# Attention by tiles of 128 queries with four heads in a bank, scores in column tiles, routing in parts of 4, 4, 4, 2 and 2 tiles

**Trace summary.** The page is one execution under the profiler, slowest core; times in us unless marked ns, Lnnn a source line. Parts: engine busy times, 40 slices in busy tenths (PEclk is TensorE's granted clock), DMA queues, the critical chain, the costliest instruction groups (busy, mean ns, idle before and its releaser), DMA issues.

```text
span 526.4 us, 7988 instructions
## 1 busy us (share of the span) xinstructions
PE 463.3 (88%) x2669; PEld 205.5 (39%) x2669; DVE 200.9 (38%) x745; ACT 326.3 (62%) x413; POOL 158.5 (30%) x188
## 2 busy tenths in 40 slices
PE   3849999999999999999999977665999999999464
PEld 1412222242322333223323233343777777776221
DVE  4730200027560165611457238510333334344025
ACT  2749999889899889998899934321323323333005
POOL 4000000000207402055001472470266656666600
PEclk9969999999999999999999988795999999999859
DMA  4377799600001100011000062004355656620082
GB/s 106 95 153 170 161 239 364 244 1 2 0 2 47 35 0 0 0 35 43 0 0 0 20 202 71 7 13 103 111 167 151 181 156 187 190 83 17 20 319 80
DMA packets 50230, 49.68 MB, mean 94 GB/s; under 512 B 6263, under 2 KB 42367, under 8 KB 50202
## 3 DMA queue, kind: packets, MB, share of 16 engines
q1 hardware_dynamic: 45594, 43.22, 28.8%
q0 software_dynamic: 4608, 6.11, 3.6%
HBM read 29.64 MB, written 22.82 MB: 100 GB/s over the span
## 4 chain that ended last, share of the span: by engine, by line
PE 76%; DVE 6%; issue 5%; DMA 4%; ACT 4%; POOL 3%; SPq 1%; POOLq 0%; ACTq 0%
PE banks L730 24%; PE banks L715 23%; PE banks L888 14%; PE banks L907 7%; POOL slots_dram L473 2%; PE banks L875 2%; ACT probs L564 2%; PE banks L765 1%; DMA probs<-routed_dram 1%; POOL routed_dram L482 1%; DMA kst<-ksplit 1%; PE banks L929 1%; PE banks L778 1%; DMA ksplit<-kparts 1%; PE banks L931 1%
## 5 line engine op out<-in xcount | busy, mean ns | idle before, releaser
L564 ACT ACTIVATE probs<-banks 128x1024 f32<-128x1024 f32 x256 | 248.4, 1021 | 28.4 <-PE banks L715 25.9
L715 PE MATMUL banks<-region,kst 75*128 (+1 forms) x512 | 138.8, 387 | 7.5 <-DMA kst<-ksplit 5.5
L730 PE MATMUL banks<-probs,vst 128*32 128x512 f32 x1024 | 137.2, 608 | 1.5 <-ACT probs L564 1.3
L482 POOL DMA_INDIRECT routed_dram<-region x80 | 78.2, 978 | 64.3 <-DVE region L1298 44.5
L715 PEld LDWEIGHTS banks<-region,kst 75*128 (+1 forms) x512 | 40.0, 98 | 143.6 <-issue 119.1
L473 POOL DMA_INDIRECT slots_dram<-rows,slot_u x64 | 62.8, 981 | 78.5 <-DVE slot_u L1236 60.2
L620 ACT ACTIVATE xnT<-banks 128x320 f32<-128x320 f32 x64 | 28.0, 437 | 83.3 <-PE banks L888 83.3
L888 PE MATMUL banks<-region 128*128 128x320 f32 x256 | 77.6, 447 | 1.8 <-ACT region L612 0.9
L1101 DVE COPY attT<-banks 128x512 f32<-128x512 f32 x16 | 11.1, 692 | 134.9 <-PE banks L730 134.9
L462 POOL COPY xfT<-xfTq 128x512 f32<-128x512 f32 x4 | 2.4, 609 | 189.2 <-DVE xfTq L1169 182.4
L888 PEld LDWEIGHTS banks<-region 128*128 128x128 f32 x256 | 46.9, 194 | 25.6 <-issue 10.6
(11 more groups left out here) (183 smaller groups left out, 347.5 us busy)
## 6 DMA issues: line engine op xcount, KB each, us to landing
slots_dram<-blank SPq DMA_DIRECT2D x16, 325.0 KB, 9.6
region<-slots_dram SPq DMA_DIRECT2D x32, 130.0 KB, 2.4
routed_dram<-zeros SPq DMA_DIRECT2D x16, 256.0 KB, 8.3
region<-L_ffn_wg_dram SPq DMA_DIRECT2D x16, 256.0 KB, 3.3
region<-L_ffn_wu_dram SPq DMA_DIRECT2D x16, 256.0 KB, 3.5
region<-L_ffn_wd_dram SPq DMA_DIRECT2D x16, 256.0 KB, 2.8
region<-qsplit SPq DMA_DIRECT2D x9, 384.0 KB
probs<-routed_dram SPq DMA_DIRECT2D x2, 1024.0 KB, 7.8
```

The costliest lines, as they stand in the source:

```text
L482: gp.indirect_dma_start(out=routed_dram[:, :], out_offset=bass.IndirectOffsetOnAxis(ap=yrow[:, k % XR, c:c + 1].bitcast(U32), axis=0), in_ ...
L564: sc.activation(probs[:, p % PBUFS, :], banks[:, s:s + 2, :].rearrange("p a n -> p (a n)"), ACT.Exp, scale=SCALE).then_inc(exp_done, 1)
L715: last = te.matmul(banks[:, 2 * ring_of(p) + j, :], kst[:, ds((q // 2) * (2 * GROUPS * CH) + (kt // CT * GROUPS + g) * CH + kt % CT * P, P ...
L730: mm = te.matmul(banks[32 * hh:32 * hh + VW, PV_BANK, :], vst[:, g % 2, kt, :], probs[:, (p - 1 + hh // 2) % PBUFS, hh % 2 * CH:(hh % 2 + ...
```

**Timings so far.**

| what | value |
|---|---|
| median of 3 runs | 530.42 us |
| profiled execution, time | 528.15 us |
| profiled execution, span | 526.4 us |
| TensorE busy | 463.3 us (88%) |
| ScalarE busy | 326.3 us (62%) |
| VectorE busy | 200.9 us (38%) |
| GpSimd busy | 158.5 us (30%) |
| first and last score matmul start | 33.3 us, 304.3 us |
| first expert's transposes start | 360.73 us |

**Task.**

```python
x = x + _layernorm(attn(_layernorm(x)))            # x: (2, 1024, 128) float32
x = x + _layernorm(ffn(_layernorm(x)))

# attn: q 16 heads, k and v 4 heads repeated 4 times, head size 8
scores = jnp.einsum('bqhd,bkhd->bhqk', q, k) * SCALE
out = jnp.einsum('bhqk,bkhd->bqhd', softmax(scores), v).reshape(B, T, 128) @ Wo

# ffn over N = 2048 tokens
shared = silu(xf @ sg) * (xf @ su) @ sd
group_scores = l2norm(xf) @ l2norm(group_centroids).T      # best 4 of 8 groups
expert_scores = l2norm(xf) @ l2norm(expert_centroids).T + bias
top_scores, top_idx = top_k(masked, 4); gates = softmax(top_scores)
pos = cumsum(onehot(top_idx)) - 1; keep = pos < 320        # a token's place in its expert
h = silu(buf @ wg) * (buf @ wu); out_e = h @ wd            # 32 experts x 320 rows
routed = sum of out_e[expert, pos] * gate * keep
```

**Modification.** A pass of attention is now one tile of 128 queries: a score bank holds the four heads of one key group for that tile (4 x 128 columns), a pair covers two groups, and after two pairs the value matmuls of all four groups run side by side, with the values read straight from `vals`. Each score matmul is written as four, of 32 key columns each, into 32 partitions each. The loop over quarters is written out; routing goes in parts of 4, 4, 4, 2 and 2 tiles, and each tile is turned and divided by itself. The reads of queries go by tokens instead of by heads, and seven 512-column and eight 128-column matmuls whose results are unused are added on TensorE ahead of attention. GpSimd no longer copies the transposed rows; VectorE writes them to `xfT` directly. The diff, cut to its core (the routing functions are the same operations with `n` tiles instead of 4):

```diff
-QUARTERS = TOK // CH
-GP = KT * REP // 2
-PAIRS = GROUPS * GP
+SEG = KT * GROUPS // 2
+PAIRS = TILES * SEG
+PARTS = [(0, 4), (4, 4), (8, 4), (12, 2), (14, 2)]
+LAST = len(PARTS) - 1
 SBUFS, PBUFS = 3, 4
 QBUFS = 3
-PV_BANK, ROUTE_BANK = 6, 7
+PV_BANK, ROUTE_BANK, TAIL_BANK = 6, 7, 5
 V_BANK, K_BANK = 6, 7
...
-ROUTE_AT = [3, 5, 7, 9, 11, 13, 32, 36, 48]
-GATE_EXP = 46
-def ring_of(p):
-    return 1 if p == PAIRS - 1 else p % SBUFS
+def bank_of(k):
+    return TAIL_BANK if k == LAST else ROUTE_BANK
...
-            def read_q(c, heads, landed):
+            def read_q(c, tokens, landed):
                 sp.wait_ge(q_stored[c], 16)
                 for a in range(NPART):
-                    sp.dma_start(qst[a * PROD:(a + 1) * PROD, :].rearrange("p (h n) -> p h n", h=HEADS)[:, heads, c * CH:(c + 1) * CH],
-                                 qsplit.rearrange("(h d) c n -> (d c) h n", d=HD)[:, heads, c * CH:(c + 1) * CH]).then_inc(landed, 16)
+                    sp.dma_start(qst[a * PROD:(a + 1) * PROD, :].rearrange("p (h n) -> p h n", h=HEADS)[:, :, tokens],
+                                 qsplit.rearrange("(h d) c n -> (d c) h n", d=HD)[:, :, tokens]).then_inc(landed, 16)
...
-            read_q(0, slice(0, REP), q_first)
+            read_q(0, slice(0, P), q_first)
             write_k(0)
             read_k(0)
-            read_q(0, slice(REP, HEADS), q_stacked[0])
+            read_q(0, slice(P, CH), q_stacked[0])
             write_q(1)
-            read_q(1, slice(0, HEADS), q_stacked[1])
+            read_q(1, slice(1 * CH, 2 * CH), q_stacked[1])
...
+            gates_at = {7 * SEG + 2: 0, 11 * SEG + 2: 1, 14 * SEG + 1: 2, PAIRS - 1: 3}
+            for p in range(PAIRS):
+                act.wait_ge(scores_ready, p + 1)
+                s = 2 * (p % SBUFS)
+                sc.activation(probs[:, p % PBUFS, :], banks[:, s:s + 2, :].rearrange("p a n -> p (a n)"),
+                              ACT.Exp, scale=SCALE).then_inc(exp_done, 1)
+                if p in gates_at:
+                    gate(gates_at[p])
...
+            def idle_products(n, of, wide):
+                for _ in range(n):
+                    te.matmul(banks[:, 1, 0:wide], ident[:], of, start=True, stop=True)
+            idle_products(8, ident[:], P)
...
+            idle_products(2, xnT[:, 1, :], CH)
...
+            idle_products(1, xnT[:, 1, :], CH)
...
-            def score_pair(q, p):
-                g, kt, pr = p // GP, p % GP // 2, p % 2
+            def score_pair(p):
+                t, kt = p // SEG, p % SEG // 2
                 for j in range(2):
-                    last = te.matmul(banks[:, 2 * ring_of(p) + j, :],
-                                     kst[:, ds((q // 2) * (2 * GROUPS * CH) + (kt // CT * GROUPS + g) * CH + kt % CT * P, P)],
-                                     qst[:, ds((g * REP + 2 * pr + j) * TOK + q * CH, CH)],
-                                     start=True, stop=True)
+                    g = 2 * (p % 2) + j
+                    keys = (t // KT) * (2 * GROUPS * CH) + (kt // CT * GROUPS + g) * CH + kt % CT * P
+                    asked = qst.rearrange("r (h n) -> r h n", n=TOK)[:, g * REP:(g + 1) * REP, t * P:(t + 1) * P]
+                    for cg in range(P // VW):
+                        last = te.matmul(banks[cg * VW:(cg + 1) * VW, 2 * (p % SBUFS) + j, :].rearrange("p (h n) -> p h n", h=REP),
+                                         kst[:, keys + cg * VW:keys + (cg + 1) * VW], asked, start=True, stop=True)
                 last.then_inc(scores_ready, 1)
-            def weigh(q, p):
-                g, kt = p // GP, p % GP // 2
-                u = q * GROUPS + g
-                if kt == 0:
-                    pe.wait_ge(vst_ready, u + 1)
-                    if not (isinstance(u, int) and u == 0):
-                        pe.wait_ge(pv_taken, u)
-                for hh in range(REP):
-                    mm = te.matmul(banks[32 * hh:32 * hh + VW, PV_BANK, :], vst[:, g % 2, kt, :],
-                                   probs[:, (p - 1 + hh // 2) % PBUFS, hh % 2 * CH:(hh % 2 + 1) * CH],
+            def weigh(p):
+                t, kt = p // SEG, p % SEG // 2
+                if kt == 0 and t:
+                    pe.wait_ge(pv_taken, t)
+                for g in range(GROUPS):
+                    mm = te.matmul(banks[32 * g:32 * g + VW, PV_BANK, :], vals[:, g, (t // KT) * KT + kt, :],
+                                   probs[:, (p - 1 + g // 2) % PBUFS, g % 2 * CH:(g % 2 + 1) * CH],
                                    start=(kt == 0), stop=(kt == KT - 1))
                 if kt == KT - 1:
                     mm.then_inc(pv_ready, 1)
...
+            def turn(t, free, bank=ROUTE_BANK):
+                def step():
+                    pe.wait_ge(pv_taken, t + 1)
+                    if free:
+                        pe.wait_ge(*free)
+                    for hh in range(REP):
+                        last = te.transpose(banks[:, bank, hh * P:(hh + 1) * P], attT[:, t % CT, hh * P:(hh + 1) * P], ident[:])
+                    last.then_inc(attT_psum, 1)
+                return step
...
+            idle_products(4, xnT[:, 1, :], CH)
+            pe.wait_ge(values_ready, 1)
             pe.wait_ge(rows_set, 32)
             pe.wait_ge(k_stacked[0], N_STACK)
             pe.wait_ge(q_first, N_STACK)
@@ -823,12 +816,34 @@
                 pe.wait_ge(cent_loaded, 64)
                 pe.wait_ge(consts_ready, 14)
-            quarter(0, {8: [rest_of_first], 20: [centroids], PAIRS - 2: [ready_to_go_on]})
-            with te.Fori(1, QUARTERS) as q:
-                quarter(q, {p: [step] for p, step in zip(ROUTE_AT, routing(q - 1, lambda t: ROUTE_BANK))})
-            pe.wait_ge(exp_done, QUARTERS * PAIRS)
-            weigh(QUARTERS - 1, PAIRS - 1)
-            *before_norm, turn_normed, score, positions = routing(QUARTERS - 1, lambda t: [ROUTE_BANK, 0, 1, 2][t])
+            steps = {
+                (0, 12): rest_of_first,
+                (1, 6): centroids, (1, 11): turn(0, (centT_ready, 1)),
+                (2, 3): turn(1, (att_ready, 1)),
+                (3, 3): turn(2, (att_ready, 2)), (3, 12): ready_to_go_on,
+                (4, 3): turn(3, (att_ready, 3)), (4, 6): turn_back(0), (4, 9): project(0),
+                (5, 10): turn(4, (proj_taken, 1)),
+                (6, 1): turn_normed(0, (att_ready, 5)), (6, 3): score(0), (6, 7): turn(5, (scores_taken, 1)),
+                (7, 3): positions(0, (att_ready, 6)), (7, 7): turn(6, (pos_taken, 1)),
+                (8, 3): turn(7, (att_ready, 7)), (8, 6): turn_back(1), (8, 9): project(1),
+                (9, 10): turn(8, (proj_taken, 2)),
+                (10, 1): turn_normed(1, (att_ready, 9)), (10, 3): score(1), (10, 7): turn(9, (scores_taken, 2)),
+                (11, 3): positions(1, (att_ready, 10)), (11, 7): turn(10, (pos_taken, 2)),
+                (12, 2): turn(11, (att_ready, 11)), (12, 4): turn_back(2), (12, 6): project(2),
+                (13, 1): turn_normed(2, (proj_taken, 3)), (13, 3): score(2), (13, 7): turn(12, (scores_taken, 3)),
+                (14, 2): positions(2, (att_ready, 13)), (14, 6): turn(13, (pos_taken, 3)), (14, 8): turn_back(3), (14, 10): project(3),
+                (15, 2): turn_normed(3, (proj_taken, 4)), (15, 4): score(3), (15, 8): turn(14, (scores_taken, 4)),
+            }
+            for p in range(SBUFS):
+                score_pair(p)
+            for p in range(PAIRS):
+                pe.wait_ge(exp_done, p + 1)
+                if p % 2:
+                    weigh(p)
+                if p + SBUFS < PAIRS:
+                    score_pair(p + SBUFS)
+                if (p // SEG, p % SEG) in steps:
+                    steps[p // SEG, p % SEG]()
...
-            for step in before_norm:
-                step()
+            turn(15, None, TAIL_BANK)()
+            positions(3, (att_ready, 15))()
+            turn_back(LAST)()
+            project(LAST)()
             pe.wait_ge(shared_loaded, 48)
-            pe.wait_ge(xfT_kept, QUARTERS - 1)
             shared_up(0)
-            turn_normed()
-            score()
+            turn_normed(LAST, (proj_taken, LAST + 1))()
+            score(LAST)()
             shared_up(1)
             shared_down(0)
-            positions()
+            positions(LAST, (scores_taken, LAST + 1))()
             for c in range(1, CHUNKS):
                 if c + 1 < CHUNKS:
-                    if c + 1 == CHUNKS - 1:
-                        pe.wait_ge(xfT_kept, QUARTERS)
                     shared_up(c + 1)
...
-            def take(q, g):
-                dve.wait_ge(pv_ready, q * GROUPS + g + 1)
-                ve.tensor_copy(attT[:, g, :], banks[:, PV_BANK, :]).then_inc(pv_taken, 1)
...
+            def take(t):
+                dve.wait_ge(pv_ready, t + 1)
+                ve.tensor_copy(attT[:, t % CT, :], banks[:, PV_BANK, :]).then_inc(pv_taken, 1)
...
+            def divide(t, bank=ROUTE_BANK):
+                dve.wait_ge(attT_psum, t + 1)
```

(204 more changed lines are left out.)

240 lines of the change are left out of this document (68 added, 172 removed).

**Forecast.** The prediction took TensorE and ScalarE as nearly tied in plain attention, and serial scatters to follow it. It summed 530 - 13 (attention) - 11 (tail) = 506 us, range 495 to 521.

**Effect.** Change in run time: -4.5%.

The changed kernel takes 506.99 us (505.24 to 509.05, 4 runs) beside 531.38 us (528.37 to 532.52) for the kernel before: ratio 0.955, interval 0.949 to 0.961. The profiled execution took 505.24 us, with a span of 503.5 us, 22.9 us less than before.

What follows compares the result with a forecast made beforehand.

Steps and rivals of the forecast that it cites:

- 13 us in attention: Attention: 13 of the 25.9 us that ScalarE idles behind scores won back by faster rounds and three fewer loop restarts.
- 11 us in the tail: Between attention and the experts: fewer scatters, turns and VectorE element work, capped by the shared expert's matmuls at 11 us.
- eight scatters: Tail, GpSimd: the last part has 8 scatters instead of 16, saving 8 x 0.98 = 7.8 us.
- The way to the first scatter: Tail, ahead of the scatters: three turns and half of VectorE's element work go, about 5 us.
- cap the gain: Tail, TensorE: the shared expert's matmuls fill most of the time behind attention and limit the saving to 11 us.
- The score tiles overlap: Attention, TensorE: four 32-column score tiles run side by side as value matmuls do, gaining 0.1 to 0.2 us per round.
- The rival: Attention: score tiles overlap badly, 51 us more on TensorE, about 27 us net, time about 557 us; slower given 0.12.
- enough to hide most inserted work: Attention: TensorE's gain of 0.1 to 0.2 us per round hides most inserted routing work; 13 of 25.9 us counted.
- ScalarE alone would need 253 us: Attention: ScalarE's 256 exponentials at 0.989 us each take 253 us by themselves.
- two engines nearly tied: Plain attention: TensorE's matmuls repeat every 1.96 us or so, ScalarE takes 1.98 us for two exponentials.
- The idle products: Start of attention: unused matmuls raise the clock for the first scores, worth 1 us, which smaller query reads take back.
- smaller reads: Query reads: their smaller size takes back the 1 us that the idle products gain.

**Why the time fell as forecast, and where the steps were off.**

The forecast was 506 us and 506.99 us were measured, but the sum was 13 us in attention and 11 us in the tail, and the traces show 5.3 and 14.7, with 3.5 us more behind them. The total came out right partly by luck, since the errors cancel.

- **Main cause: the tail, with its small last part.** Of 22.9 us in the span, 14.7 lie between the last value matmuls and the experts, and 3.5 behind it, since TensorE no longer idles 9.7 us there and the experts start at 2.4 GHz. With the last four tiles put back into one part, the tail grew from 40.07 to 52.95 us and the wait for the scattered rows came back with 10.4 us. The whole kernel lost only 6.8 us by it (513.8 us), since attention became 9.0 us shorter: the small part is paid for with waits there, of which more below. The forecast had the mechanism of the tail and took 7.8 us for eight scatters from their busy time of 0.98 us; they start 1.28 us apart, so eight are 10.3 us. The way to the first scatter shrank from 29.1 to 23.6 us (5 us were forecast). The forecast also said that the shared expert's matmuls would cap the gain, at 11 us instead of 12.8. They do end last now, and take 1.3 us off. Where rows bind, the transposes start 6.2 us behind the last scatter's start (347.76 - 341.59 with four parts); by that they could have started at 340.0, and started at 341.3. So 10.3 + 5.5 - 1.3 = 14.5 of the 14.7 us. That the clock would stay up for the experts, 2.8 us, was missed.
- **The score tiles overlap.** The forecast said that TensorE would gain 0.1 to 0.2 us per round; the plain round (the score and value matmuls of two pairs, with nothing inserted) went from 1.96 to 1.83 us, and 1.72 us is TensorE's own pace. With full-width scores alone put back, the kernel took 518.4 us, 11.4 us more, and attention 9.6 us more. Over the 98 rounds between the third and the 101st group of value matmuls, ahead of every wait for VectorE, the tiles save 10.4 us, 0.106 us a round, at the lower end of the forecast. The rival, tiles that don't overlap and cost 51 us, is ruled out.
- **The failed step: "enough to hide most inserted work".** The forecast expected to win back 13 of the 25.9 us that ScalarE sat idle behind scores; attention became 5.3 us shorter, and that idle time rose to 30.8 us. Column tiles brought 9.6 us and the matmuls ahead of attention 2.6 us, but the new order gave 9.3 us back: two of the copies that free the bank of the value matmuls stand on VectorE behind the norms of the routing, TensorE waits 2.4 and 3.9 us for them, and runs at half clock behind both. With these two copies on ScalarE, and three of TensorE's steps of routing one or two pairs later, attention took 258.0 instead of 267.3 us and the kernel 497.4 us. The forecast looked at engines' busy time and not at what one copy would stand behind in VectorE's order. Inserted work is also less well hidden than was thought: a round with four transposes in it takes 2.43 us with tiles and 2.41 us without.
- **"ScalarE alone would need 253 us" was wrong.** The distance of 0.989 us between exponentials before was TensorE's pace. Given faster scores, they follow each other every 0.915 us, 234 us for 256. Before, attention was bound by TensorE alone, not by two engines nearly tied.
- **The idle products** (the matmuls with unused results ahead of attention) were forecast at 1 us, taken back by smaller reads. Without them the first three groups of value matmuls came 2.6 us later behind the first score, at half clock. The kernel took 3.5 us more, but the rest of that lies in clock falls that nothing ties to them. What the reads by tokens cost was not measured apart.
- **Left open:** by whole attention 9.6 + 2.6 - 9.3 = 2.9 of the 5.3 us are accounted for. Cut in three, the account closes better. Up to the third group of value matmuls 2.5 us are gained (8.84 to 6.32 us from the first score), by the clock. From there to the 101st group 11.8 us are gained (206.9 to 195.0), 10.4 of them by the tiles. Behind it 9.1 us are lost (56.9 to 66.0), and with the two copies on ScalarE they are not (56.7). Open are 1.4 us in the middle, which no run takes apart: at each of the three points where its loop starts a new quarter, the kernel before shows one round of 3.34 us behind one of 1.67 or 1.76, instead of two of 1.97, some 3.3 us together. The changed kernel has none of these, so what it inserts by single tiles costs more than before.

**What to carry to other kernels.**

Where matmuls of full width alternate with column-tiled ones, tile the first too: here the pass cost no more, and a plain round became 0.13 us shorter, 0.24 us where TensorE alone set it. When the last piece of a pipeline is followed by serial work such as scatters, make that piece small, and price the serial work by the distance between starts, not by busy time. When a copy that frees a matmul's bank shares an engine with long chains, follow its place in that engine's order: a short wait of TensorE costs its length, and can cost as much again in clock (here 2.9 us behind a wait of 2.4).

**What the runs showed of the hardware.**

- Full-array work between column-tiled matmuls takes the tiles' gain away for that round: four transposes of 128 columns add 2.43 - 1.72 = 0.71 us to TensorE's own pace with tiled scores, and 2.41 - 1.96 = 0.45 us with full-width ones.
- The granted clock fell to 0.50 (1.2 GHz) behind some short waits of TensorE and not behind others. At the first of the two waits for VectorE, it fell after 2.41 us in two kernels, stayed at 1.00 after 2.42 us in a third, and stayed at 1.00 after 1.77 us in a fourth. The same rounds behind it took 8.2 and 6.8 us where it fell, and 5.3 and 5.2 us where it did not. At the second wait, of 3.27 to 3.85 us, it fell in all three kernels that had it.
- The recorded duration of an exponential rose from 1021 to 1046 ns while the distance between two fell from 0.98 to 0.915 us: the durations overlap, and a mean alone tells nothing about the pace.
